# Self-attention with the values as the stationary operand, in column halves, and the division by the softmax sums moved to GpSimd

## The chip, the cores and the metric

The kernel runs on one core of a Trainium2 chip. The metric is the device time of one execution in microseconds (us); lower is better. The engines are named as in the profile: PE (TensorE, its weight loads shown apart as PEld), DVE (VectorE), ACT (ScalarE), POOL (GpSimd).

## The reference

One decoder layer over 4 x 1024 tokens of width 256: self-attention inside segments of 128 tokens, cross-attention to a context of 77 tokens, a mixture of eight experts with a shared one, each followed by a residual and a layer norm. The change touches only the self-attention. Cut to that:

```python
x = seq * rsqrt(mean(seq * seq) + eps) * g
q, k, v = heads(x @ w_qkv.T)                  # 16 heads of 64
q, k = rope(q), rope(k)
# per segment of 128 tokens: 16 memory keys and values per head stand ahead of the 128 own ones
k, v = concat(pm[0], k), concat(pm[1], v)     # 144 keys
scores = where(j - 16 <= i, q @ k.T * 64 ** -0.5, -1e30)
out = softmax(scores) @ v                      # [128 tokens, 16 heads, 64]
x = layernorm(x + out.reshape(...) @ w_out.T)
```

## The kernel before, in words

The 4096 tokens are 32 segments of 128 (four segments make a tile `T` of 512 tokens). The order of all work is written out by hand, as a list of steps that every engine walks through in the same order, doing its own share of each step. `ORDER` is the list for one segment `s`; the steps `g x p r` in it prepare the next segment `s + 1`:

- `x0 x1`: transposes of the input on PE; ACT and DVE split the result into two fp16 parts.
- `p0` to `p5`: the q, k, v projections, six fp16 matmuls of 512 columns each. For `p0` to `p3` DVE multiplies by cosines and sines (three instructions, L1223 to L1226) and POOL adds the two products (`roped`, L1032). For `p4 p5` ACT copies the values to SBUF.
- `r0` to `r3`: four PE transposes each of roped q or k, copied out by ACT.
- `s0` to `s3`: the scores of four heads. PE adds the causal mask by a bf16 matmul (L1107) and multiplies keys and queries of 64 rows (L1111), two heads at a time in the two row halves of the array. The scores have one PSUM slot (`ps_s`). DVE takes the extreme of each row (L1230), ACT takes four exponentials (L1349, one per head), and only then is the slot free for the next `s`.
- `t0` to `t3`: four PE transposes of the probabilities (L1117), copied out by ACT (L1359). `m0 m1` do the same for the 16 memory columns, which POOL first gathers (L1042).
- `a0 a1`, eight heads each: two matmuls with the memory values (L1133), then eight products (L1137) in which the transposed probabilities of a head, 128 x 128, are stationary and its values with a column of ones, 65 columns, stream. The ones column gives the sum of the probabilities. DVE takes its reciprocal (L1239) and multiplies the output by it (L1242, `heads_out`).
- `o0 o1`: four PE transposes each of `heads_out` (L1144), then split in two fp16 parts by ACT (L1363) and DVE (L1210).
- `y0 y1`: the output projection, twelve fp16 matmuls each (L1152); DVE adds the result to the residual (L1250).

All other PSUM results share six slots in turn (`ps_work`); a step that takes a slot waits until its use six before is drained. From tile 1 on, the steps of the cross-attention, norms and router of the tile before (`cross_steps`) are mixed in: each dot in its list `LAYER` takes some of the self-attention's steps. The dots are not even, so of each four segments one is filled densely with cross-attention matmuls, and others hardly (they hold the norm and the router steps, which are DVE work). After segment 31 a second block, `experts`, begins.

Of the kernel before, what the change touches and what calls it, by code (L numbers as in the profile page):

```python
# [53 lines left out]

BEFORE = "w0 x0 x1 g w1 p0 w2 p1 w3 p2 r0 w4 p3 r1 w5 p4 r2 p5 r3 wo".split()
ORDER = "g x0 x1 s0 z1 p0 p1 s1 t0 p2 r0 s2 t1 m0 p3 r1 s3 a0 p4 t2 o0 r2 t3 m1 y0 r3 a1 p5 o1".split()


def segment_steps(s):

    n = s + 1
    for step in BEFORE if s < 0 else ORDER:
# [6 lines left out]
        elif kind in "xpr":  # L69
            if n < SEGS:  # L70
                yield (kind, n, int(k))
        elif kind == "z":
            if s > 0:
                yield ("y", s - 1, 1)
        else:
            yield (kind, s, int(k))
# [49 lines left out]
def attention_steps():  # L126
# [4 lines left out]
    for T in range(TILES):  # L131
# [18 lines left out]
        if T + 1 == TILES:  # L150
            own.append(("y", SEGS - 1, 1))
# [94 lines left out]
USES = {kind: 1 for kind in "x p r t m o y ck cv cb tx cq cs ca cw to co t2 cr kp".split()}  # L246
# [627 lines left out]
def self_attention(nc, c):  # L874
# [6 lines left out]
    with ExitStack() as ctx:  # L881
# [34 lines left out]
        v = sb("v_and_one", [P, 2, H, DH + 1])  # L916
        vm = sb("mem_v_blocks", [P, 2, 8, DH + 1])
# [4 lines left out]
        pmT = sb("mem_probs_transposed", [P, 2, SEG])  # L922
        rc = sb("sum_reciprocal", [P, H])
        o = sb("heads_out", [P, H, DH])
# [23 lines left out]
        s_step = sem("mem_probs_waited")  # L948
# [18 lines left out]
        def _(sp):  # L967
# [5 lines left out]
            def load(T):  # L973
# [3 lines left out]
                if T >= 2:  # L977
# [12 lines left out]
                     (cmask[:, :, :], dram["causal"]), (vm[:, 0, :, :], dram["mem_v"][0]), (vm[:, 1, :, :], dram["mem_v"][1]),  # L990
# [26 lines left out]
        def _(pool):  # L1017
            pool.memset(v[:, :, :, DH:DH + 1], 1.0).then_inc(s_static, 1)
# [8 lines left out]
            for step in ATTENTION:  # L1027
# [9 lines left out]
                elif kind == "s" and step[2] % 2 == 1:  # L1037
                    s, k = step[1:]
                    for p in range(k - 1, k + 1):
                        pool.wait_ge(*rs.done(score(s, p)))  # L1040
                    pool.sem_inc(s_step, 1)
                    pool.tensor_copy(pm[:, 4 * k - 4:4 * k + 4, :], prob[:, 4 * k - 4:4 * k + 4, SEG:NK]).then_inc(s_pm, 1)  # L1042
# [12 lines left out]
        def _(pe):  # L1055
            pe.wait_ge(s_id, 16)
            waited = False
            for step in ATTENTION:
# [38 lines left out]
                if kind == "s":  # L1097
                    cur = s % 2
                    if s == 0 and k == 0:
                        pe.wait_ge(s_small, SMALL)  # L1100
                        pe.wait_ge(s_static, 3)
# [12 lines left out]
                if kind == "t":  # L1114
                    pe.wait_ge(*rs.done(score(s, k)))
# [3 lines left out]
                if kind == "m":  # L1119
                    pe.wait_ge(s_pm, s * 2 + k + 1)  # L1120
                    pe.transpose(at[:, 0:P], pm[:, 8 * k:8 * k + 8, :], ident[:, :]).then_inc(filled, 1)
                if kind == "a":
                    pe.wait_ge(*rw.done(USE["m", s, k]))
                    for h in range(2):
                        pe.wait_ge(*rw.done(USE["t", s, 2 * k + h]))
                    if k == 1:
                        pe.wait_ge(*rw.done(USE["p", s, 5]))
                    else:
# [706 lines left out]
```

## Time and profile before

| | |
|---|---|
| median of 3 runs | 1696.01 us (1692.99 to 1697.75) |
| the profiled execution | 1695.45 us, its span 1693.6 us |
| PE busy | 1507.7 us, 89% of the span |
| DVE, ACT, POOL busy | 56%, 46%, 27% |
| self-attention, first scores to last output projection | 42.21 to 1208 us of the span |

Busy time is the union of an engine's instructions. In a timeline a group of instructions has its start and the time to its modelled end; since matmuls are pipelined, what a group costs a full PE is the distance from its start to the start of the next group. An fp32 matmul stands in the trace as two instructions, an fp32 transpose as one. The trace prints the name `heads_out_transposed_split` as `ads_out_transposed_split`.

### The profile page before, as it was taken

The page shows a single profiled execution, that of the slowest core. Times are in us where ns is not written, and L with a number is a line of the kernel's source. Part 1 is how long each engine was busy: PE and PEld are TensorE (multiplying, and loading weights), DVE is VectorE, ACT ScalarE, POOL GpSimd, SP SyncE. Part 2 cuts the span into 40 slices and gives each one's busy share as a digit, 9 for nine tenths or more (in the row PEclk, how much of TensorE's full clock was granted, in tenths as well). Part 3 has the DMA queues.
Part 4 walks back from the last instruction along what each step waited for, and adds up shares of the span by engine and source line. Part 5 has one row for each costly group of instructions (what it writes and reads, how often), then busy time and mean ns, then how long its engine had stood idle before and what let it go on. Part 6 is the DMA issues. An engine that isn't in the chain of part 4 may idle for free. (4 is left out here: it accounts for less than half of the span.)

```text
span 1693.6 us, 29756 instructions
## 1 busy us (share of the span) xinstructions
PE 1507.7 (89%) x10360; PEld 1094.7 (65%) x10360; DVE 943.3 (56%) x2519; ACT 782.7 (46%) x1853; POOL 464.5 (27%) x440
## 2 busy tenths in 40 slices
PE   3989999999999989988988999998669899999985
PEld 1666676677667667766766676676437677766643
DVE  5555665555666456556656555554236454466465
ACT  3443644554564455444535554454225444444422
POOL 1212422232342223223313322231135042231070
PEclk9998999999999999999999999999689999999988
DMA  6071001001100110110001001100481254344241
GB/s 189 2 248 41 19 20 49 31 20 38 63 20 19 48 33 26 31 62 20 20 19 61 20 19 46 37 10 14 157 305 63 70 186 136 104 146 143 88 134 47
DMA packets 99741, 118.58 MB, mean 70 GB/s; under 512 B 15895, under 2 KB 88132, under 8 KB 99601
## 3 DMA queue, kind: packets, MB, share of 16 engines
q1 hardware_dynamic: 79584, 75.81, 13.8%
q10 hardware_dynamic: 13872, 24.09, 4.4%
q0 software_dynamic: 6144, 16.79, 3.1%
q8 instruction: 91, 1.49, 0.4%
q14 instruction: 50, 0.40, 0.1%
HBM read 64.62 MB, written 52.04 MB: 69 GB/s over the span
## 5 line engine op out<-in xcount | busy, mean ns | idle before, releaser
L1032 POOL TENSOR_TENSOR roped<-rot_cos,rot_sin 128x512 f32<-128x512 f32 x128 | 165.0, 1292 | 534.8 <-DVE rot_sin L1226 534.8
L1089 PE MATMUL ps_work<-w_qkv_split,x_transposed_split 128*128 128x512 f16 x1152 | 288.7, 392 | 22.1 <-DVE x_transposed_split L1205 16.7
L1349 ACT ACTIVATE probs<-ps_s,score_bias 128x144 f32<-128x144 f32 x512 | 153.0, 385 | 282.9 <-DVE score_bias L1230 282.7
L1089 PEld LDWEIGHTS ps_work<-w_qkv_split,x_transposed_split 128*128 128x128 f16 x1152 | 114.7, 102 | 138.8 <-issue 44.2
L1137 PEld LDWEIGHTS ps_work<-v_and_one,probs_transposed 128*128 128x128 f32 x1024 | 120.4, 193 | 21.8 <-issue 21.8
L1137 PE MATMUL ps_work<-v_and_one,probs_transposed 128*128 128x65 f32 x1024 | 129.3, 280 | 0.0
L1223 DVE TENSOR_TENSOR rot_cos<-ps_work,rope_scaled 128x512 f32<-128x512 f32 x128 | 88.0, 688 | 72.8 <-PE ps_work L1089 67.8
L1625 DVE SCALAR_TENSOR_TENSOR silu_gate<-ps_m,silu_gate 128x352 f32<-128x352 f32 (+2 forms) x102 | 57.2, 561 | 117.6 <-PE ps_m L1589 59.6
L535 POOL TENSOR_TENSOR x_scores<-x_scores,x_max 128x1232 f32<-128x1232 f32 x32 | 72.3, 2260 | 169.8 <-DVE x_max L717 169.8
L1230 DVE TENSOR_REDUCE score_bias<-ps_s 128x4 f32<-128x576 f32 x128 | 96.3, 753 | 37.7 <-PE ps_s L1111 36.9
L1152 PE MATMUL ps_work<-w_out_split,ads_out_transposed_split 128*128 128x256 f16 x768 | 99.4, 282 | 20.1 <-DVE ads_out_transposed_split L1210 19.5
L1210 DVE SCALAR_TENSOR_TENSOR ads_out_transposed_split<-ps_work,ads_out_transposed_split 128x512 f16<-128x512 f32 x64 | 44.2, 691 | 127.4 <-ACT ads_out_transposed_split L1363 127.4
L1525 POOL DMA_INDIRECT x_scores<-values_by_expert,pair_place x64 | 62.0, 968 | 179.1 <-DMA values_by_expert<-pairs_out 128.2
L1334 ACT ACTIVATE v_and_one<-ps_work,rms_reciprocal 128x512 f32<-128x512 f32 x64 | 44.0, 688 | 139.3 <-PE ps_work L1089 139.3
L1714 ACT ACTIVATE silu_gate<-ps_m 128x352 f32<-128x352 f32 (+2 forms) x102 | 50.3, 493 | 109.9 <-PE ps_m L1552 72.3
L1111 PE MATMUL ps_s<-k_transposed,q_transposed 64*128 64x144 f32 x1024 | 100.9, 317 | 0.0
L1152 PEld LDWEIGHTS ps_work<-w_out_split,ads_out_transposed_split 128*128 128x128 f16 x768 | 75.0, 101 | 38.6 <-issue 23.7
L1608 PE MATMUL ps_m<-w_down_split,x_then_y 128*128 (+1 forms) x702 | 90.9, 274 | 5.5 <-DVE pairs_transposed_split L1658 4.1
L1111 PEld LDWEIGHTS ps_s<-k_transposed,q_transposed 64*128 64x128 f32 x1024 | 72.6, 192 | 31.7 <-issue 31.7
L1589 PE MATMUL ps_m<-w_gate_split,pairs_transposed_split 128*128 x468 | 82.7, 313 | 7.3 <-ACT pairs_out L1753 5.6
L1589 PE MATMUL ps_m<-w_up_split,pairs_transposed_split 128*128 x468 | 83.3, 315 | 1.9 <-DVE x_then_y L1667 1.7
L1359 ACT COPY probs_transposed<-ps_work 128x512 f32<-128x512 f32 x128 | 77.0, 602 | 16.9 <-PE ps_work L1117 16.9
(232 smaller groups left out, 3070.2 us busy)
## 6 DMA issues: line engine op xcount, KB each, us to landing
expert_split<-expert_weights_split ACTq DMA_DIRECT2D x27, 384.0 KB, 2.6
tokens_by_expert<-zero_rows SPq DMA_DIRECT2D x2, 4992.0 KB, 25.7
x_then_y<-tokens_by_expert SPq DMA_DIRECT2D x78, 128.0 KB
values_by_expert<-pairs_out SPq DMA_DIRECT2D x78, 128.0 KB
x_then_y<-in_x SPq DMA_DIRECT2D x8, 512.0 KB, 4.4
x_rows<-x_heads_then_x SPq DMA_DIRECT2D x8, 512.0 KB, 2.8
x_split_rows<-x_transposed_split SPq DMA_DIRECT2D x8, 512.0 KB, 3.0
x_split_loaded<-x_split_rows SPq DMA_DIRECT2D x8, 512.0 KB, 6.6
```

The lines of the kernel that those rows point to most:

```text
L535: pool.tensor_tensor(x, x, bcast(c.mx[:, t % 2, :].rearrange("p (g h) -> p g h", g=KD), 3, NCTX), ALU.subtract).then_inc(c.s_sub, 1)
L1032: pool.tensor_tensor(roped[:, k, :, :].rearrange("p h (s j) -> p s h j", s=2), rot_a[:, k % 2, :].rearrange("p (s h j) -> p s h j", s=2, h=8),
L1089: ins = pe.matmul(at, xT[:, zx, h, :], wqkv[:, zw, h, ch * 512:(ch + 1) * 512], start=(h == 0 and z == 0), stop=(h == KD - 1 and z == 2))
L1111: ins = pe.matmul(ps_s[:, z, p * NK:(p + 1) * NK], qT[half, cur, 2 * k + p, :], kt[half, cur, 2 * k + p, :], start=False, stop=(p == 1))
L1137: ins = pe.matmul(out[h][:, j * (DH + 1):(j + 1) * (DH + 1)], pT[:, head, :], v[:, s % 2, head, :], start=False, stop=(j == 3))
L1152: ins = pe.matmul(at[:, 0:D], oT[:, zo, 4 * k + j, :], wo[:, zw, 4 * k + j, :], start=(j == 0 and z == 0), stop=(j == 3 and z == 2))
L1223: dve.tensor_tensor(rot_a[:, k % 2, :].rearrange("p (q j) -> p q j", q=16), at.rearrange("p (q j) -> p q j", q=16), bcast(cos, 1, 16), ALU ...
L1230: dve.tensor_reduce(nm[:, 4 * k:4 * k + 4].rearrange("p (h z) -> p z h", z=2), ps_s[:, :, 0:2 * NK].rearrange("p z (h k) -> p z h k", h=2) ...
L1349: ins = act.activation(prob[:, 4 * k + h, :], ps_s[:, h % 2, (h // 2) * NK:(h // 2 + 1) * NK], ACT.Exp, bias=nm[:, 4 * k + h:4 * k + h + 1 ...
L1359: act.copy(pT[:, 4 * k:4 * k + 4, :], at.rearrange("p (h t) -> p h t", h=4)).then_inc(drained, 1)
L1589: ins = pe.matmul(ps_m[:, u % 4, 0:I], xq[:, q % 2, zx, k, :], w_e, start=(k == 0 and p == 0), stop=(k == KD - 1 and p == 2))
L1608: ins = pe.matmul(at[:, 0:D], hQ[0:m, q % 2, zh, n * P:(n + 1) * P], w_t, start=(n == 0 and p == 0), stop=(n == len(IT) - 1 and p == 2))
```

## The change

- The values lose their column of ones and become the stationary operand: 128 keys x 64 columns per head. The transposed probabilities, 128 columns, stream. The output comes out transposed, 64 rows per head: an even head goes to partitions 0 to 63 of the PSUM slot, the odd one to 64 to 127, in turn (`e`). The memory values are stationary too (64 rows, 128 columns, two heads at once).
- So the output transposes (`o0 o1`) and `heads_out` are gone; ACT and DVE split the PSUM result directly. `a0` and `a1` become one step `a0` with all 16 heads and two slots.
- The sums come from the exponentials (`accum_out`), DVE takes their reciprocals from SBUF, and POOL multiplies the probabilities of four heads, and their memory columns, by them before they are transposed: a new step `n0` to `n3`. `t` now waits for `n`.
- The order within a segment changes. `y0` and `y1` both run in the next segment.

```diff
-ORDER = "g x0 x1 s0 z1 p0 p1 s1 t0 p2 r0 s2 t1 m0 p3 r1 s3 a0 p4 t2 o0 r2 t3 m1 y0 r3 a1 p5 o1".split()
+ORDER = "g x0 x1 s0 z0 p0 n0 s1 z1 p1 t0 n1 s2 r0 p2 t1 n2 s3 m0 r1 p3 t2 n3 p4 r2 t3 m1 r3 p5 a0".split()
...
-                    pool.tensor_copy(pm[:, 4 * k - 4:4 * k + 4, :], prob[:, 4 * k - 4:4 * k + 4, SEG:NK]).then_inc(s_pm, 1)
+                elif kind == "n":
+                    s, k = step[1:]
+                    heads = slice(4 * k, 4 * k + 4)
+                    pool.wait_ge(s_recip, s * 4 + k + 1)
+                    pool.tensor_tensor(prob[:, heads, 0:SEG], prob[:, heads, 0:SEG], bcast(rc[:, heads], 2, SEG), ALU.mult
+                                       ).then_inc(s_norm, 1)
+                    pool.tensor_tensor(pm[:, heads, :], prob[:, heads, SEG:NK], bcast(rc[:, heads], 2, MEM), ALU.mult
+                                       ).then_inc(s_pm, 1)
...
                 if kind == "t":
-                    pe.wait_ge(*rs.done(score(s, k)))
+                    pe.wait_ge(s_norm, s * 4 + k + 1)
...
+                    for n in range(4):
+                        g, j = divmod(n, 2)
+                        for z in range(2):
+                            half = slice(64 * z, 64 * z + 64)
+                            pe.matmul(out[z][:, n, :], vm[half, g, 4 * z + 2 * j:4 * z + 2 * j + 2, :], pmT[half, g, :],
+                                      start=(n == 0), stop=False)
+                    for z in range(2):
+                        for n in range(4):
+                            g, j = divmod(n, 2)
+                            if j == 0:
+                                pe.wait_ge(*rw.done(USE["t", s, 2 * g + z]))
+                            for e in range(2):
+                                head = 8 * g + 4 * z + 2 * j + e
+                                ins = pe.matmul(out[z][64 * e:64 * e + 64, n, :], v[:, s % 2, head, :], pT[:, head, :],
+                                                start=False, stop=(n == 3))
+                        ins.then_inc(rw.filled[(use + z) % c.slots], 1)
-                if kind == "o":
-                    for h in range(2):
-                        pe.wait_ge(*rw.done(USE["a", s, k] + h))
-                    for j in range(4):
-                        ins = pe.transpose(at[:, j * P:(j + 1) * P], o[:, 8 * k + 2 * j:8 * k + 2 * j + 2, :], ident[:, :])
-                    ins.then_inc(filled, 1)
...
+                if kind == "n":
+                    s, k = step[1:]
+                    heads = slice(4 * k, 4 * k + 4)
+                    dve.wait_ge(*rs.done(score(s, k)))
+                    dve.reciprocal(rc[:, heads], sums[:, heads]).then_inc(s_recip, 1)
...
-                                             ACT.Exp, bias=nm[:, 4 * k + h:4 * k + h + 1], scale=-1.0)
+                                             ACT.Exp, bias=nm[:, 4 * k + h:4 * k + h + 1], scale=-1.0,
+                                             accum_out=sums[:, 4 * k + h:4 * k + h + 1])
```

PE before, in a segment of tile 0 (no cross-attention mixed in), from the last scores `s3` to the end of the segment: `a0 p4 t2 o0 r2 t3 m1 y0 r3 a1 p5 o1`.

```order
L1111 MATMUL ps_s<-k_transposed,q_transposed 128x144 x4
L1133 MATMUL ps_work<-mem_v_blocks,mem_probs_transposed 128x260 x2
L1137 MATMUL ps_work<-v_and_one,probs_transposed 128x65 x8
L1089 MATMUL ps_work<-w_qkv_split,x_transposed_split 128x512 x6
L1117 MATMUL ps_work<-identity,probs 128x128 x4
L1144 MATMUL ps_work<-identity,heads_out 128x128 x4
L1095 MATMUL ps_work<-identity,roped 128x128 x4
L1117 MATMUL ps_work<-identity,probs 128x128 x4
L1121 MATMUL ps_work<-identity,mem_probs 128x128
L1152 MATMUL ps_work<-w_out_split,heads_out_transposed_split 128x256 x12
L1095 MATMUL ps_work<-identity,roped 128x128 x4
L1133 MATMUL ps_work<-mem_v_blocks,mem_probs_transposed 128x260 x2
```

PE of the change at the same place, from `s3` on: `m0 r1 p3 t2 p4 r2 t3 m1 r3 p5 a0`.

```order
L1113 MATMUL ps_s<-k_transposed,q_transposed 128x144 x4
L1123 MATMUL ps_work<-identity,mem_probs 128x128
L1097 MATMUL ps_work<-identity,roped 128x128 x4
L1091 MATMUL ps_work<-w_qkv_split,x_transposed_split 128x512 x6
L1119 MATMUL ps_work<-identity,probs 128x128 x4
L1091 MATMUL ps_work<-w_qkv_split,x_transposed_split 128x512 x6
L1097 MATMUL ps_work<-identity,roped 128x128 x4
L1119 MATMUL ps_work<-identity,probs 128x128 x4
L1123 MATMUL ps_work<-identity,mem_probs 128x128
L1097 MATMUL ps_work<-identity,roped 128x128 x4
L1091 MATMUL ps_work<-w_qkv_split,x_transposed_split 128x512 x6
L1133 MATMUL ps_work<-mem_probs_transposed,mem_v_blocks 128x128 x8
```

The product with the values (L1142, 16 matmuls of 64 x 128) follows behind the last row; it stands once per segment instead of twice, the `L1144` transposes are gone, and only one projection, one roped transpose and one projection separate `s3` from `t2` and `t2` from `t3`.

POOL before, in the same segments: the additions of `roped` and the gathering of the memory columns.

```order
L1032 TENSOR_TENSOR roped<-rot_cos,rot_sin 128x2x8x32 x6
L1042 COPY mem_probs<-probs 128x128
L1032 TENSOR_TENSOR roped<-rot_cos,rot_sin 128x2x8x32 x2
L1042 COPY mem_probs<-probs 128x128
L1032 TENSOR_TENSOR roped<-rot_cos,rot_sin 128x2x8x32 x2
```

POOL of the change there:

```order
L1032 TENSOR_TENSOR roped<-rot_cos,rot_sin 128x2x8x32 x5
L1041 TENSOR_TENSOR probs<-probs,sum_reciprocal 128x4x128
L1043 TENSOR_TENSOR mem_probs<-probs,sum_reciprocal 128x64
L1032 TENSOR_TENSOR roped<-rot_cos,rot_sin 128x2x8x32
L1041 TENSOR_TENSOR probs<-probs,sum_reciprocal 128x4x128
L1043 TENSOR_TENSOR mem_probs<-probs,sum_reciprocal 128x64
```

Behind each addition there now stand a multiplication of 4 x 128 columns and one of 64, and the addition of step `p` stands ahead of the multiplication of step `n` that follows it.

## Rows read from the trace of the kernel before

**Rows 1.** The page: busy time and share of each engine.

```profile
PE 1507.7 (89%) x10360; PEld 1094.7 (65%) x10360; DVE 943.3 (56%) x2519; ACT 782.7 (46%) x1853; POOL 464.5 (27%) x440
```

**Rows 2.** Windows, one segment each; busy: PE, PEld, DVE, ACT, POOL; clock, DMA.

```profile
67.82:93.79 25.97, 24.67 (x186) 17.57 (x184) 12.98 (x31) 12.55 (x37) 5.63 (x6) 1.00 0.00 1
...
342.51:381.23 38.72, 38.72 (x274) 29.34 (x273) 25.21 (x56) 20.22 (x47) 13.83 (x10) 1.00 0.07 21
...
418.65:454.26 35.61, 31.72 (x235) 23.22 (x232) 22.59 (x79) 19.26 (x49) 9.37 (x9) 1.00 0.30 95
454.26:484.52 30.26, 28.46 (x206) 20.14 (x204) 19.05 (x63) 17.32 (x45) 9.84 (x11) 1.00 0.07 22
1170.82:1208.00 37.18, 27.67 (x168) 20.41 (x165) 11.58 (x39) 13.76 (x36) 2.89 (x4) 0.74 0.08 29
```

**Rows 3.** Waits of PE, 154 to 1208 us: total, times, longest.

```profile
PE ps_s L1107 <- ACT probs L1349: 16.8, 10, 4.1
PE ps_work L1152 <- DVE ads_out_transposed_split L1210: 15.2, 18, 2.7
```

**Rows 4.** Timeline of PE, one segment: start, time to end, line, count, wait.

```profile
80.20 0.41 PE L1107 MATMUL ps_s<-causal_mask,identity_bf 128*128 128x288 bf16 x2
80.54 0.76 PE L1111 MATMUL ps_s<-k_transposed,q_transposed 64*128 64x144 f32 x8
81.13 0.60 PE L1133 MATMUL ps_work<-mem_v_blocks,mem_probs_transposed 64*128 64x260 f32 x4
81.67 2.00 PE L1137 MATMUL ps_work<-v_and_one,probs_transposed 128*128 128x65 f32 x16
83.50 1.46 PE L1089 MATMUL ps_work<-w_qkv_split,x_transposed_split 128*128 128x512 f16 x6
84.80 0.60 PE L1117 MATMUL ps_work<-identity,probs 128*128 128x128 f32 x4
85.23 0.60 PE L1144 MATMUL ps_work<-identity,heads_out 128*128 128x128 f32 x4
...
89.36 0.71 PE L1133 MATMUL ps_work<-mem_v_blocks,mem_probs_transposed 64*128 64x260 f32 x4
...
91.84 0.38 PE L1089 MATMUL ps_work<-w_qkv_split,x_transposed_split 128*128 128x512 f16 x1
```

**Rows 5.** Timeline of PE, instructions that start in 205.20 to 205.26.

```profile
205.21 0.39 PE L1111 MATMUL ps_s<-k_transposed,q_transposed 64*128 64x144 f32 x2
```

**Rows 6.** Timeline of DVE, the same segment as rows 4.

```profile
79.96 0.69 DVE L1223 TENSOR_TENSOR rot_cos<-ps_work,rope_scaled 128x512 f32<-128x512 f32 x1 [1.22 <-PE ps_work L1089]
80.57 0.41 DVE L1225 TENSOR_TENSOR rot_sin<-ps_work,rope_scaled 128x256 f32<-128x256 f32 x1
80.90 0.41 DVE L1226 TENSOR_TENSOR rot_sin<-ps_work,rope_scaled 128x256 f32<-128x256 f32 x1
81.35 0.76 DVE L1230 TENSOR_REDUCE score_bias<-ps_s 128x4 f32<-128x576 f32 x1
```

**Rows 7.** Timeline of POOL, the same segment.

```profile
73.70 2.52 POOL L1032 TENSOR_TENSOR roped<-rot_cos,rot_sin 128x512 f32<-128x512 f32 x2 [15.90 <-DVE rot_sin L1226]
76.92 0.29 POOL L1042 COPY mem_probs<-probs 128x128 f32<-128x128 f32 x1 [0.71 <-issue]
```

**Rows 8.** The page's groups: a POOL operation with broadcast operand, DVE reciprocals.

```profile
L535 POOL TENSOR_TENSOR x_scores<-x_scores,x_max 128x1232 f32<-128x1232 f32 x32 | 72.3, 2260 | 169.8 <-DVE x_max L717 169.8
...
L1239 DVE RECIPROCAL sum_reciprocal<-ps_work 128x4 f32<-128x4 f32 x128 | 22.4, 180 | 100.1 <-PE ps_work L1137 99.9
```

**Rows 9.** Timeline of ACT, the same segment: a sum read out, and four exponentials.

```profile
77.11 0.45 ACT L1313 ACTIVATE x_squared<-x_then_y 128x256 f32<-128x256 f32 x1
77.43 0.23 ACT L1313 ACTIVATION_READ_ACCUMULATOR x_squared<-x_then_y 128x1 f32 x1
77.52 0.62 ACT L1343 ACTIVATE q_transposed<-ps_work 128x512 f32<-128x512 f32 x1
...
82.14 1.19 ACT L1349 ACTIVATE probs<-ps_s,score_bias 128x144 f32<-128x144 f32 x4 [1.04 <-DVE score_bias L1230]
```

More of the change, by code:

```diff
@@ L73, in segment_steps @@
             if s > 0:
-                yield ("y", s - 1, 1)
+                yield ("y", s - 1, int(k))
         else:
@@ L245 @@
 RSQRT_STEPS = 12
-USES = {kind: 1 for kind in "x p r t m o y ck cv cb tx cq cs ca cw to co t2 cr kp".split()}
+USES = {kind: 1 for kind in "x p r t m y ck cv cb tx cq cs ca cw to co t2 cr kp".split()}
 USES["a"] = 2
@@ L1130, in _ @@
-                    out = [c.slot(use + h)[:, 0:4 * (DH + 1)] for h in range(2)]
-                    for h in range(2):
-                        half = slice(64 * h, 64 * h + 64)
-                        pe.matmul(out[h], pmT[half, k, :], vm[half, k, 4 * h:4 * h + 4, :], start=True, stop=False)
-                    for h in range(2):
-                        for j in range(4):
-                            head = 8 * k + 4 * h + j
-                            ins = pe.matmul(out[h][:, j * (DH + 1):(j + 1) * (DH + 1)], pT[:, head, :], v[:, s % 2, head, :],
-                                            start=False, stop=(j == 3))
-                        ins.then_inc(rw.filled[(use + h) % c.slots], 1)
@@ new lines, in _ @@
+                    out = [c.slot(use + z).rearrange("p (n t) -> p n t", n=4) for z in range(2)]
+                    for n in range(4):
[14 more added lines that the diff above has]
+                        ins.then_inc(rw.filled[(use + z) % c.slots], 1)
@@ L1359, in _ @@
                     act.copy(pT[:, 4 * k:4 * k + 4, :], at.rearrange("p (h t) -> p h t", h=4)).then_inc(drained, 1)
-                if kind == "o":
-                    s, k = step[1:]
-                    act.wait_ge(*rw.full(use))
-                    act.activation(oT[:, 0, 4 * k:4 * k + 4, :], at.rearrange("p (j t) -> p j t", j=4),
-                                   ACT.Copy, scale=OUT_X).then_inc(s_ohi, 1)
+                if kind == "a":
+                    s = step[1]
+                    for z in range(2):
+                        act.wait_ge(*rw.full(use + z))
+                        act.activation(oT[:, 0, 4 * z:4 * z + 4, :], c.slot(use + z).rearrange("p (n t) -> p n t", n=4),
+                                       ACT.Copy, scale=OUT_X).then_inc(s_ohi, 1)
 def experts(nc, c, out):
```

60 lines of the change are left out of this document (20 added, 40 removed).

## The prediction

> **What bounds the kernel now.** I read the page first: PE is busy 89% of the span, DVE 56%, ACT 46%, POOL 27% [rows 1]. The page is a mean over two blocks, and the change touches only the first, so I then took windows of one segment each [rows 2]. Tile 0, where nothing else is mixed in: the segment from 67.82 to 93.79 us takes 25.97 us, PE is busy 24.67 of it. In tile 2 the segment that holds most of the cross-attention (342.51) takes 38.72 us and PE has not one gap. Two that hold mostly norm and router steps (418.65, 454.26) take 35.61 and 30.26 us with 3.89 and 1.80 us of PE idle. The clock is 1.00 in all. So PE's own work bounds the dense segments; the light ones are PE's work plus a few waits. The last segment (1170.82) is another case: nothing is left to prepare, PE is busy 27.67 of 37.18 us and its clock is 0.74, so it follows a chain of waits. The waits list [rows 3] says which waits exist from tile 1 on: the score slot freed by ACT's exponentials (16.8 us in 10 waits) and the output projection behind DVE's split (15.2 us in 18). Both are small beside 1054 us. Whatever shortens PE's work per segment counts, unless it comes back as a wait. There are 32 segments.
>
> **What PE saves.** Distances from start to start [rows 4]: four fp32 transposes cost 0.43 us (84.80 to 85.23), so 0.108 us per instruction that streams 128 fp32 columns. `a0` costs 81.13 to 83.50 = 2.37 us, `a1` 89.36 to 91.84 = 2.48 us, together 4.85. `o0 o1` are eight transposes, 0.86. In all 5.7 us per segment go.
>
> In `a`, the 16 instructions of L1137 take 1.83 us, 0.114 each, though they stream 65 columns, half of a transpose: what they pay for is loading 128 columns of probabilities as weights. The new form streams 128 columns against 64 columns of weights. Its 32 instructions would cost 32 x 0.108 = 3.46 us one after the other, and half of it, 1.73, if the two column halves work at the same time. No row before shows column halves. The nearest are the row halves of the scores: two matmuls start together at 205.21 [rows 5], and eight instructions of 144 columns take 0.59 us (80.54 to 81.13) where one after the other they would take 8 x 0.108 x 144/128 = 0.97 and in perfect pairs 0.49. The 0.1 left over is the price of going into the mode. L1133 says the same on the way out: 4 instructions of 260 columns, 0.88 in a row, 0.44 in pairs, measured 0.54. So I take pairs: 1.73 us. The memory values become 16 instructions of 128 columns in row-half pairs, 8 x 0.108 = 0.86. Changes of mode: in, from row to column halves, out, each 0.1 to 0.2, and `s3` now has its own way out: 0.6. Sum 3.2. **PE saves 5.7 - 3.2 = 2.5 us per segment**; without overlap of the column halves 0.8.
>
> The Trainium skill (TensorEngine Tiling (Array Packing), Key Properties) says that a change of tiling mode drains the engine, which speaks against a step with one more mode. The 0.1 us on entry and exit above is what the trace has for it; one extra switch is at most 0.2 x 32 = 6 us, and it is in the 3.2.
>
> **What the other engines get.** ACT: each of 512 exponentials gets a read-out of its sum. The trace has such a read-out, 0.23 us long, and the next instruction starts 0.09 behind its start [rows 9]. So four exponentials, 1.19 us, become about 1.55 (4 x 0.09), at most 1.19 + 4 x 0.23 = 2.1. That is 16 x 0.09 = 1.4 us of ACT per segment, beside 12.55 busy of 25.97: no bound. DVE loses the multiplication of L1242 and keeps a reciprocal of 0.18 us [rows 8]: less than before. POOL gets four multiplications of 512 columns and four of 64. Its 512-column addition takes 1.26 us (2.52 for two) [rows 7]; by the broadcast form, 2260 ns for 1232 columns [rows 8], 512 would take 0.94. I take 1.26, the same size and two SBUF operands; with 0.25 for the small one (0.29 for 128 columns, rows 7), and without the two gathers, POOL goes from 5.63 to 5.63 + 6.0 - 0.6 = 11 us of 26. Not a bound in throughput, but now inside the chain to PE.
>
> The Trainium skill (GPSIMD Engine Reference, Performance versus the Vector engine) puts a two-input operation at about 2.6 cycles an element at 1.2 GHz and calls GpSimd the wrong engine for elementwise work: 1.1 us for 512 elements. The row, 1.26, is a little worse; by the Trainium skill's figure the waits below would each be 0.15 shorter.
>
> **Which waits arise.** I follow one light segment by the new order. Three numbers: a score step costs PE 0.93 us (80.20 to 81.13) plus the way out, 1.03; a projection 1.30; four transposes 0.43 [rows 4]. From the end of scores to DVE 0.22 us (81.13 to 81.35), reduction 0.76, exponentials 1.55 [rows 6, 9]: the slot is free 2.55 us after `s`. The chain that matters is that on DVE and POOL the rotations and the addition of step `p` stand ahead of the reciprocal and multiplication of step `n`. From the end of `p_k`: 0.2 to DVE, rotations 1.35 (79.96 to 81.31) [rows 6], addition 1.26, multiplication 1.26, hand-overs 0.1 = 4.15 us until `t_k` may start.
> - `s1` behind `y0 p0` (2.6 us) against 2.55, but DVE reduces `s0` only behind the split of the second half of `a0` and of `x`: wait 0.4.
> - `t0` behind `p0`: `s1 y1 p1` = 3.6 plus that 0.4: wait 0.15.
> - `t1` behind `p1`: `t0 s2 r0 p2` = 3.2: wait 0.9.
> - `t2` behind `p2`: `t1 s3 m0 r1 p3` = 3.3 plus the 0.9: none.
> - `t3` behind `p3`: `t2 p4 r2` = 2.2: wait 1.95.
>
> Together 3.4 us. The 1.3 us of waits before (25.97 - 24.67, all on DVE's split of the output) go, as `y0` now has `x0 x1 s0` ahead of it. Light segment without anything mixed in: 24.67 - 2.5 + 3.4 = 25.6 against 25.97: -0.4. A dense segment has some 13 us of other PE work among these steps, which covers most of it: I leave 0.4 of waits, net -2.1. Half-filled: waits 1.2, net -1.3. Light ones of tiles 1 to 7: some filler, but also norm and router steps on DVE ahead of the rotations, so waits that grow by 2.0, net -0.5. The last segment has no projections to cover anything: the readouts and four multiplications lie in its chain, partly against `o` that goes; I take +2.
>
> **Sum.** 4 x -0.4 - 7 x 2.1 - 7 x 1.3 - 13 x 0.5 + 2 = -30 us. On the profiled execution that is 1695.45 - 30 = 1665; the median shown, 1696.01, lies 0.6 above it, so 1666. The expert block starts when the first one ends and shifts with it.
>
> **Rivals.**
> - **The column halves don't overlap** (fp32, two full-height streams at once; nothing in the trace shows it, the row halves share no partitions). This is the case on the other side, and the one where the change doesn't do what it is built for. Price 1.73 us x 32 = 55, so 1666 + 55 = 1721, slower. It decides from the point where a pair costs more than 0.108 + 30/(32 x 16) = 0.167 us. For it: no row. Against it: the row halves [rows 5]. Chance 0.15.
> - **The wait on POOL eats the saving.** Each of `t1`, `t3` and in part `t0`, `t2` moves one for one with the multiplication: about 3 x d in the 18 light segments and 1 x d in the 14 others, 68 us per us. At 1.7 us instead of 1.26 the gain is gone: 1696. With the read-out at 0.23 too (score slot 0.5 later, twice a segment) it would be about 1710. For it: POOL is in order, in the dense segments the 2.26 us subtraction [rows 8] stands in the same queue. Against: 0.94 by the broadcast form. Chance 0.17, centre 1700.
> - **Mixed-in work covers the waits.** Then all 32 segments save about 2.5: 80 us less, with the waits of rows 3 in part gone: 1616, or 1628 if tile 0 and the last segment don't follow. For it: 1054 us of the block hold 28 segments with filler. Against: the light segments have 2 to 4 us of idle already. Chance 0.13.
> - My forecast, 1640 to 1690: 0.55.
>
> **How the numbers follow.** Predicted 1666, the likeliest case. The range takes in its own (1640 to 1690), most of the covered case and half of the POOL case: 1628 to 1706; outside it lie the missing overlap and the ends of the other two, 0.2. Within 0.3% (5 us) is about what a measurement of this kernel tells from no change. Faster by more: 0.55 + 0.13 + 0.03 = 0.71. Same: 0.08, from the POOL case. Slower: 0.15 and 0.06 of it = 0.21.
>
> **What the profile after would show.** Right: the matmuls with the values start in pairs, and from the first memory-value matmul to the next step is 3 to 3.3 us; L1144's transposes gone; PE busy per light segment near 22.2; PE waits at the transposes of the probabilities with POOL named, longest at `t3`, near 2 us; POOL multiplications at 0.94 to 1.3 us; a read-out behind each exponential. Wrong: product with the values at 3.4 us per segment or more; POOL multiplications above 1.7; waits at the transposes in the dense segments as large as in tile 0; or PE's granted clock below 1.00 in stretches where it was 1.00, because of the new waits.

## The result and the profile after

The changed kernel takes 1707.31 us (median of 20 runs, 1699.17 to 1716.69); the kernel before, run beside it on the same chip, 1700.38 (20 runs, 1689.09 to 1708.86). The ratio is 1.0053 with a 95% interval of 1.0034 to 1.0072: slower by half a per cent. The forecast was 1666 us, with a range that ended at 1706. It had the wrong sign: a saving of 30 us was expected.

The profiled execution of the changed kernel has a span of 1705.2 us against 1693.6. Its page answers to [rows 1]:

```profile
PE 1443.2 (85%) x10360; PEld 1029.4 (60%) x10360; DVE 909.0 (53%) x2391; ACT 838.0 (49%) x2365; POOL 610.6 (36%) x631
```

PE has 64.5 us less to do and the span is still longer. The place is read from one window over segments 4 to 30, from the first scores of segment 4 to the first scores of segment 31 (columns as in [rows 2]). First the kernel before, then the changed one:

```profile
154.02:1170.82 1016.80, 947.18 (x6565) 698.00 (x6564) 597.99 (x1621) 503.16 (x1210) 289.50 (x256) 0.97 0.10 30
```

```profile
149.93:1185.08 1035.15, 900.53 (x6566) 648.32 (x6564) 570.19 (x1516) 550.31 (x1642) 411.83 (x418) 0.95 0.09 30
```

The stretch grew by 18.35 us. PE is busy 46.65 us less, but idle 134.62 us instead of 69.62, so 65.0 more, and its clock fell from 0.97 to 0.95. The ends went the other way. Tile 0 begins 0.4 us earlier and takes 108.1 instead of 111.8 us (154.02 - 42.21; the first scores now stand at 41.79). The last segment ends earlier too. The last output projection of the kernel before, then that of the changed one, which holds both halves:

```profile
1204.89 2.72 PE L1152 MATMUL ps_work<-w_out_split,ads_out_transposed_split 128*128 128x256 f16 x12 [1.57 <-DVE ads_out_transposed_split L1210]
```

```profile
1212.99 2.78 PE L1151 MATMUL ps_work<-w_out_split,ads_out_transposed_split 128*128 128x256 f16 x24 [0.71 <-DVE ads_out_transposed_split L1235]
```

From its first scores to this end the last segment takes 1207.61 - 1170.82 = 36.8 us before and 1215.77 - 1185.08 = 30.7 now. What stands behind it to the end of the span, the expert block, takes 3.4 us longer (489.4 against 486.0); no run here was made to explain that.

What PE waits for, 150 to 1208 us, against [rows 3]:

```profile
PE ps_work L1119 <- POOL probs L1041: 74.6, 47, 3.9
PE ps_work L621 <- ACT x_probs_transposed L856: 19.2, 10, 3.3
PE ps_s L1109 <- ACT probs L1343: 15.8, 19, 1.9
```

The waits for DVE's split (15.2 us) are gone. A new one, the transposes of the probabilities behind POOL's division, is five times that. Three segments, answering to the first, second and fourth of [rows 2]:

```profile
66.96:91.80 24.84, 22.36 (x187) 15.00 (x185) 11.37 (x28) 14.35 (x53) 10.05 (x12) 1.00 0.00 1
335.06:380.44 45.38, 38.43 (x273) 28.36 (x272) 23.31 (x52) 22.16 (x63) 18.40 (x16) 0.96 0.06 18
...
453.62:486.14 32.52, 26.39 (x206) 17.70 (x204) 20.54 (x59) 19.21 (x61) 14.18 (x17) 1.00 0.06 18
```

The segment with nothing mixed in takes 1.13 us less. The dense segment 9, which had no gap in PE, went from 38.72 to 45.38 us and has 6.95 us of gaps. The light segment 12 went from 30.26 to 32.52; its gaps grew from 1.80 to 6.13 us. Segment 5, dense too, fell from 38.06 to 36.82, so it isn't density by itself.

PE where the product with the values begins, in tile 0, against [rows 4]:

```profile
63.69 1.16 PE L1133 MATMUL ps_work<-mem_probs_transposed,mem_v_blocks 64*128 64x128 f32 x16
64.78 1.97 PE L1142 MATMUL ps_work<-probs_transposed,values 128*64 128x128 f32 x32
66.68 0.44 PE L1081 MATMUL ps_work<-identity,x_then_y 128*128 128x128 f32 x2
```

The group costs 66.68 - 63.69 = 2.99 us, and the product itself 1.90. One by one, its 32 instructions start in pairs: 64.782 and 64.789, then 0.109 us later the next pair of 0.007 us distance, and so on to 66.471 and 66.478. The two column halves work at the same time. The page's groups, against [rows 8] and [rows 9]:

```profile
L1343 ACT ACTIVATE probs<-ps_s,score_bias 128x144 f32<-128x144 f32 x512 | 187.7, 380 | 263.2 <-DVE score_bias L1223 262.8
...
L1119 PE MATMUL ps_work<-identity,probs 128*128 128x128 f32 x512 | 84.0, 289 | 85.1 <-POOL probs L1041 84.8
...
L1041 POOL TENSOR_TENSOR probs<-probs,sum_reciprocal 128x512 f32<-128x512 f32 x128 | 133.1, 1040 | 49.1 <-DVE sum_reciprocal L1230 49.1
...
L1343 ACT ACTIVATION_READ_ACCUMULATOR probs<-ps_s,score_bias 128x1 f32 x512 | 104.9, 205 | 0.0
```

POOL's multiplication takes 1.04 us. It isn't slow; it starts late. The longest wait of segment 9 shows why. PE, then POOL, then DVE of the changed kernel:

```profile
363.63 0.60 PE L1097 MATMUL ps_work<-identity,roped 128*128 128x128 f32 x4
368.13 1.09 PE L1119 MATMUL ps_work<-identity,probs 128*128 128x128 f32 x4 [3.90 <-POOL probs L1041]
369.01 1.06 PE L609 MATMUL ps_work<-identity,x_scores 128*128 128x128 f32 x4
```

```profile
362.05 1.26 POOL L1032 TENSOR_TENSOR roped<-rot_cos,rot_sin 128x512 f32<-128x512 f32 x1 [4.80 <-DVE rot_sin L1219]
364.74 2.25 POOL L536 TENSOR_TENSOR x_scores<-x_scores,x_max 128x1232 f32<-128x1232 f32 x1 [1.43 <-DVE x_max L718]
366.95 1.04 POOL L1041 TENSOR_TENSOR probs<-probs,sum_reciprocal 128x512 f32<-128x512 f32 x1
```

```profile
363.23 1.44 DVE L718 TENSOR_REDUCE x_max<-x_scores 128x16 f32<-128x1232 f32 x1 [0.48 <-DVE x_scores L713]
364.58 0.17 DVE L1230 RECIPROCAL sum_reciprocal<-probs_sum 128x4 f32<-128x4 f32 x1
```

Read backwards: `t3` needs the multiplication, which ends at 367.99. It stood behind the cross-attention's subtraction, 2.25 us long, on POOL. That stood behind a reduction of 1.44 us on DVE, and the reciprocal stood behind that same reduction. The mixed-in work doesn't cover the wait; it is what makes it. The four transposes behind the wait cost 0.88 us from start to start (368.13 to 369.01), twice the 0.43 of [rows 4]: the clock fell to 1.2 GHz during the gap. Windows of the changed kernel across the gap:

```profile
365.00:370.00 5.00, 1.87 (x9) 1.90 (x10) 0.00 (x0) 0.64 (x2) 3.23 (x3) 0.79 0.01 3
370.00:375.00 5.00, 5.00 (x44) 3.79 (x44) 0.48 (x1) 3.42 (x6) 0.00 (x0) 0.87 0.00 0
```

### The profile page after: what moved, and what is told of

Its sections match the earlier page's. It is cut to its first block and busy times, and to the rows that moved or that the text cites. A ratio compares the mean times of both kernels' runs of the same rounds, so it can differ in the third digit from the quotient of the medians.

```text
span 1705.2 us, 30104 instructions
## 1 busy us (share of the span) xinstructions
PE 1443.2 (85%) x10360; PEld 1029.4 (60%) x10360; DVE 909.0 (53%) x2391; ACT 838.0 (49%) x2365; POOL 610.6 (36%) x631
## 3 DMA queue, kind: packets, MB, share of 16 engines
q8 instruction: 91, 1.49, 0.4%
## 5 line engine op out<-in xcount | busy, mean ns | idle before, releaser
L1091 PE MATMUL ps_work<-w_qkv_split,x_transposed_split 128*128 128x512 f16 x1152 | 296.2, 395 | 26.3 <-DVE x_transposed_split L1204 17.7
L1343 ACT ACTIVATE probs<-ps_s,score_bias 128x144 f32<-128x144 f32 x512 | 187.7, 380 | 263.2 <-DVE score_bias L1223 262.8
L1119 PE MATMUL ps_work<-identity,probs 128*128 128x128 f32 x512 | 84.0, 289 | 85.1 <-POOL probs L1041 84.8
L1041 POOL TENSOR_TENSOR probs<-probs,sum_reciprocal 128x512 f32<-128x512 f32 x128 | 133.1, 1040 | 49.1 <-DVE sum_reciprocal L1230 49.1
L1119 PEld LDWEIGHTS ps_work<-identity,probs 128*128 128x128 f32 x512 | 61.2, 147 | 117.4 <-issue 111.3
L1343 ACT ACTIVATION_READ_ACCUMULATOR probs<-ps_s,score_bias 128x1 f32 x512 | 104.9, 205 | 0.0
L621 PE MATMUL ps_work<-ctx_v_blocks,x_probs_transposed 128*128 128x136 f32 x560 | 81.3, 307 | 19.2 <-ACT x_probs_transposed L856 19.2
L621 PEld LDWEIGHTS ps_work<-ctx_v_blocks,x_probs_transposed 128*128 128x128 f32 x560 | 77.0, 214 | 24.2 <-issue 23.2
## 6 DMA issues: line engine op xcount, KB each, us to landing
tokens_by_expert<-zero_rows SPq DMA_DIRECT2D x2, 4992.0 KB, 25.6
```

The costliest lines, as they stand in the source:

```text
L621: ins = pe.matmul(at[:, g * OG:(g + 1) * OG], c.pT[:, t % 2, g * NCH + ch, :], c.vbd[:, g, ch, :], start=(ch == 0), stop=(ch == NCH - 1))
L1041: pool.tensor_tensor(prob[:, heads, 0:SEG], prob[:, heads, 0:SEG], bcast(rc[:, heads], 2, SEG), ALU.mult).then_inc(s_norm, 1)
L1091: ins = pe.matmul(at, xT[:, zx, h, :], wqkv[:, zw, h, ch * 512:(ch + 1) * 512], start=(h == 0 and z == 0), stop=(h == KD - 1 and z == 2))
L1119: ins = pe.transpose(at[:, h * P:(h + 1) * P], prob[:, 4 * k + h, 0:SEG], ident[:, :])
L1343: ins = act.activation(prob[:, 4 * k + h, :], ps_s[:, h % 2, (h // 2) * NK:(h // 2 + 1) * NK], ACT.Exp, bias=nm[:, 4 * k + h:4 * k + h + 1 ...
```

## The experiments

My theory from the two traces: PE saves what was forecast, but `t` now hangs on two queues in which cross-attention work and step `p` stand ahead, and the gaps also cost clock. The rivals: the division costs too much wherever it stands; POOL is the wrong engine for it; the read-outs of the sums slow ACT; the column halves don't overlap and PE saves less than it seems. Ratios are to the kernel before, with 95% intervals; the changed kernel is 1.0053.

**Without the division ahead of `t`.** The multiplication of the 512 columns is left out, so the result is not divided by its sums, and `t` waits for the exponentials only.

```diff
-                    pool.tensor_tensor(prob[:, heads, 0:SEG], prob[:, heads, 0:SEG], bcast(rc[:, heads], 2, SEG), ALU.mult
-                                       ).then_inc(s_norm, 1)
...
-                    pe.wait_ge(s_norm, s * 4 + k + 1)
+                    pe.wait_ge(*rs.done(score(s, k)))
```

> The changed kernel without the division of the 128 own columns of the probabilities: POOL's 512-column multiplication is left out and the transposes wait for the exponentials alone (POOL still multiplies the memory columns). Everything else, the order too, stays. Queue theory (the saving on PE is real, 85 us of waits at the transposes and some 15 us of lower clock behind them eat it): the time falls by 75 to 100 us against the changed kernel, to about 0.945 to 0.96 of the kernel before; waits at L1119 below 10 us. Read-out theory (ACT's longer exponentials hold the queues): little changes at the transposes, the time falls by less than 20 us. Order theory (the new order of steps costs it, whatever the chain): less than 20 us too.

Measured 1652.36 us, 0.9702 (0.9645 to 0.9759), 3.5% below the changed kernel. Three of its waits:

```profile
PE ps_s L1107 <- ACT probs L1341: 27.0, 29, 2.0
PE ps_work L621 <- ACT x_probs_transposed L856: 23.2, 12, 5.9
PE ps_work L1121 <- POOL mem_probs L1041: 21.8, 16, 3.9
```

The division and the wait for it are what made the change lose: some 60 us hang on them. That is less than the 75 to 100 expected. Part of the 84.8 us came back elsewhere, as waits for the memory columns, which POOL still divides, and for the score slot (27.0 us against 17.3 in the changed kernel, over the whole span).

**The division on DVE.**

```diff
+                    dve.wait_ge(s_recip, s * 4 + k + 1)
+                    dve.tensor_tensor(prob[:, heads, 0:SEG], prob[:, heads, 0:SEG], bcast(rc[:, heads], 2, SEG), ALU.mult
+                                      ).then_inc(s_norm, 1)
```

> The changed kernel with the 512-column multiplication on DVE, directly behind its reciprocal; POOL keeps the memory columns. Queue theory: POOL's queue (the addition, the 2.25 us subtraction, the weight conversion) drops out of the chain, DVE's stays and gets 128 x about 0.6 us more: waits at the transposes fall from 85 to 20 to 45 us, the time is 0.97 to 0.99 of the kernel before. If the chain is late because of DVE's queue rather than POOL's, the waits stay above 60 us and the time stays at 1.00 or above. Read-out theory: no change beyond 5 us.

Measured 1736.9 us, 1.0199 (1.0140 to 1.0258): a miss, on the wrong side. DVE, then POOL, of this kernel in tile 0, and its waits:

```profile
74.44 0.17 DVE L1228 RECIPROCAL sum_reciprocal<-probs_sum 128x4 f32<-128x4 f32 x1
74.64 1.77 DVE L1230 TENSOR_TENSOR probs<-probs,sum_reciprocal 128x512 f32<-128x512 f32 x1
76.33 0.74 DVE L1221 TENSOR_REDUCE score_bias<-ps_s 128x4 f32<-128x576 f32 x1
```

```profile
74.60 1.27 POOL L1032 TENSOR_TENSOR roped<-rot_cos,rot_sin 128x512 f32<-128x512 f32 x1 [10.99 <-DVE rot_sin L1217]
```

```profile
L1230 DVE TENSOR_TENSOR probs<-probs,sum_reciprocal x128: 691/1488/2756, 47.6 to 1238.7; 128x512 f32<-128x512 f32 x128
```

```profile
PE ps_work L1117 <- DVE probs L1230: 57.8, 35, 4.7
PE ps_s L1107 <- ACT probs L1344: 55.0, 53, 2.4
```

At its shortest the multiplication takes 0.69 us on DVE; its median is 1.49 and its longest 2.76 (the three numbers of the row are shortest, median and longest, in ns). Here it starts 0.04 us behind POOL's addition and takes 1.77: it is held until the addition ends at 75.87, and then does its own work. While held it blocks the next reduction of scores, and the score slot with it: 55.0 us. The Trainium skill (SBUF — State Buffer, Who interferes with whom) says that a DVE instruction with two SBUF inputs contends with a GpSimd instruction that reads SBUF, that only the port pair that they share causes contention, as an exclusive lock, and that the order of issue decides who blocks. The trace agrees: POOL's addition began first, at 74.60, and DVE was held to its end. POOL isn't the wrong engine in this order of steps; DVE beside it is worse. With `n` ahead of `p` the division wasn't tried on DVE.

**`n` ahead of `p`.** Only the order of the list: a segment's division no longer stands behind the next projection's rotation and addition on DVE and POOL.

```diff
-ORDER = "g x0 x1 s0 z0 p0 n0 s1 z1 p1 t0 n1 s2 r0 p2 t1 n2 s3 m0 r1 p3 t2 n3 p4 r2 t3 m1 r3 p5 a0".split()
+ORDER = "g x0 x1 s0 z0 n0 p0 s1 z1 n1 p1 t0 s2 r0 n2 p2 t1 s3 m0 r1 n3 p3 t2 p4 r2 t3 m1 r3 p5 a0".split()
```

> The changed kernel with each step n ahead of the projection it stood behind: on DVE the reciprocal comes before the three rotations, on POOL the multiplication before the addition. Queue theory: the chain loses 1.35 us of rotations and 1.26 us of addition, in the segments without mixed-in work the waits at the transposes vanish, where the subtraction stands in between they stay: waits 30 to 50 us, time 0.975 to 0.99 of before. Against it: DVE may now stand idle before the reciprocal until the exponentials are done and the rotations come later. Read-out and order theory: within 10 us of the changed kernel.

Measured 1659.52 us, 0.9753 (0.9691 to 0.9814), and again in five rounds:

> The kernel with the steps n ahead of the steps p once more, in five rounds and beside the two that follow. Expected 0.975 of the kernel before again, 0.970 to 0.981, if the gain is that of the order; nearer 0.99 if the first measurement was lucky.

Measured 1659.09 us, 0.9785 (0.9752 to 0.9818). It beats both kernels. Segments 4 to 30, segment 9 and two of the waits (whole span) of the second run, then segments 4 to 30 of the first:

```profile
146.33:1135.44 989.11, 880.53 (x6567) 630.15 (x6564) 569.03 (x1516) 546.26 (x1642) 412.74 (x418) 0.97 0.10 31
```

```profile
323.99:362.28 38.29, 36.49 (x273) 26.86 (x272) 23.24 (x52) 21.75 (x63) 18.55 (x16) 1.00 0.07 22
```

```profile
PE ps_work L1119 <- POOL probs L1041: 11.6, 9, 2.9
PE ps_work L1097 <- POOL roped L1032: 11.5, 12, 2.9
```

```profile
147.82:1142.28 994.46, 885.77 (x6565) 634.88 (x6564) 568.38 (x1513) 547.09 (x1642) 413.12 (x418) 0.96 0.10 31
```

All instructions are those of the changed kernel. The waits at `t` fell from 84.8 to 11.6 us. The price is 11.5 us of waits for `roped`, now the later of the two on POOL, where the changed kernel had none, and waits that grew elsewhere: for the score slot from 17.3 to 26.9 us, in the cross-attention for its transposed probabilities from 19.2 to 25.4. So of the 73 us saved at `t`, only part shows in the idle time. With the clock at 0.97 as before, PE is busy 880.53 against 947.18 us: 66.65 us over 27 segments, **2.47 us each**. Against the changed kernel PE is idle 26.0 us less (108.58 against 134.62) and busy 20.0 us less for the same work. The first run has the same idle time, 108.69 us, and is busy 14.8 us less. So the second number depends on the execution, 15 to 20 us; that it is the clock, the table further down shows.

**Without the read-outs of the sums.** The exponentials write no sums; the reciprocals are taken of a constant 64, so the result is not divided by its sums.

```diff
+            pool.memset(sums[:, :], 64.0)
...
-                                             ACT.Exp, bias=nm[:, 4 * k + h:4 * k + h + 1], scale=-1.0,
-                                             accum_out=sums[:, 4 * k + h:4 * k + h + 1])
+                                             ACT.Exp, bias=nm[:, 4 * k + h:4 * k + h + 1], scale=-1.0)
```

> The changed kernel without the sums: the exponentials have no read-out, the reciprocals are taken of a constant (so the division is by a constant). Queue theory: ACT gives the scores 0.35 us earlier, a tenth of the chain: 5 to 20 us faster than the changed kernel. Read-out theory: most of the lost gain comes back, 40 us or more.

Measured 1689.06 us, 0.9949 (0.9916 to 0.9982): 1.0% below the changed kernel, some 18 us. The read-outs cost that, but the waits at `t` didn't shrink (88.6 us); those for the score slot did, 17.3 to 9.0 (all over the whole span).

**The subtraction behind the division on POOL.** Where a cross-attention subtraction stands between `p` and `n` in POOL's queue, nine places in all, it runs behind `n`; the other engines keep their order.

```diff
+        if step[0] == "n" or step[0] in ("p", "tx", "t2", "ca", "ce"):
+            out += [step] + late if step[0] == "n" else late + [step]
+            late = []
+        elif step[0] == "cs" and step[3] == 3:
+            late.append(step)
...
-            for step in ATTENTION:
+            for step in pool_order(ATTENTION):
```

> The changed kernel with one thing moved on POOL: where the cross-attention's 2.25 us subtraction stands directly ahead of a multiplication of step n (9 of 28 places: steps cs 0 3, 1 0, 1 2, 2 3, 3 0, 3 2, 4 3, 5 0, 5 2), it goes directly behind it. Queue theory: the transposes of segments 6, 9, 14, 17, 22 and 25 get their probabilities up to 2.25 us earlier; their waits, 3.4 to 3.9 us each, fall to 1.5 to 2, in all 10 to 20 us with the clock, minus what the later subtraction costs the cross-attention: 5 to 20 us faster than the changed kernel. DVE-queue theory (the reciprocal is what is late): no change there.

Measured 1693.95 us, 0.9992 (0.9963 to 1.0021), 0.6% below the changed kernel. The wait of 3.90 us in segment 9 became 1.79, that of 3.77 in segment 6 became 1.65. So the 2.25 us subtraction was in those waits and isn't all of them. Segments 4 to 30:

```profile
148.61:1173.78 1025.17, 906.99 (x6567) 651.88 (x6564) 573.06 (x1516) 549.76 (x1642) 411.96 (x418) 0.95 0.09 30
```

PE is idle 16.4 us less than in the changed kernel (118.18) and busy 6.5 us more with the same work: the clock took back part.

**The halves in turn.** All even heads of a slot, then all odd ones. Among the 16 matmuls of a segment the column half then changes three times instead of fifteen.

```diff
-                            for e in range(2):
...
+                        for e in range(2):
+                            for n in range(4):
```

> The changed kernel with the 32 instructions with the values in another order: per slot all even heads first, then all odd ones, so that consecutive matmuls use the same column half. Overlap theory: the group costs 3.4 us instead of 1.9 (32 x 0.108), 1.5 us more in each of 32 segments, 40 to 50 us slower than the changed kernel, 1.03 of before. If the halves do not overlap in the changed kernel, or overlap whatever the order, nothing changes.

Measured 1730.67 us, 1.0182 (1.0142 to 1.0223), 1.3% above the changed kernel, less than expected. PE of this kernel at the same place in tile 0:

```profile
64.94 2.57 PE L1142 MATMUL ps_work<-probs_transposed,values 128*64 128x128 f32 x32
67.44 0.33 PE L1081 MATMUL ps_work<-identity,x_then_y 128*128 128x128 f32 x1
```

2.50 us against 1.90, 0.6 us per segment or 19 of the 22 us. In turn, an instruction costs 0.078 us, alternating 0.059, and one that fills all columns 0.108. The halves do overlap. Why it costs less than 0.108 when in turn, the starts of the single instructions tell. Each half gets a block of eight at a time. The blocks start at 64.94, 65.43, 65.93 and 66.42, 0.49 us apart, where eight in a row would take 0.87; the first four and the last four instructions run alone. So in turn the blocks still overlap at their ends, and only part of the overlap was taken away.

**The long waits filled.** Twelve matmuls of 512 fp16 columns, whose result nobody reads, ahead of the wait at the nine longest places. They take the place of idling and add nothing to what is computed.

```diff
+LONG_WAITS = {(6, 0), (14, 0), (8, 2), (16, 2), (24, 2), (9, 3), (17, 3), (25, 3), (28, 3)}
...
+                    if (s, k) in LONG_WAITS:
+                        for _ in range(12):
+                            pe.matmul(at, wqkv[:, 0, 0, 0:P], wqkv[:, 0, 0, 0:512], start=True, stop=True)
```

> The changed kernel with 12 unused fp16 matmuls of 512 columns (2.6 us) ahead of the wait for the probabilities in the nine places where it is longest, 3.0 to 3.9 us (segment and step: 6 0, 14 0, 8 2, 16 2, 24 2, 9 3, 17 3, 25 3, 28 3). They lie inside the wait, so by themselves they cost nothing. Clock theory (the granted clock falls in and behind these waits, and PE's next 3 to 7 us at 1.2 GHz are part of the loss): the clock stays at 1.00 there and the time falls by 8 to 20 us against the changed kernel. If the lower clock costs nothing because the next steps wait anyway: within 4 us.

Measured 1689.42 us, 0.996 (0.9939 to 0.9981): 0.9% below the changed kernel, some 16 us, with more work on PE and nothing changed on any other engine. Segments 4 to 30:

```profile
148.73:1160.23 1011.50, 900.67 (x6674) 638.49 (x6672) 570.34 (x1516) 549.07 (x1642) 411.71 (x418) 0.98 0.10 31
```

Busy is 900.67 us, as much as in the changed kernel, though 108 matmuls of at least 0.215 us each (23 us) were added. The rest of the work took that much less, at a clock of 0.98. So a gap also costs through the clock. (This execution, 1678.74 us, is the fastest of the ten; by the medians the gain is the 16 us.)

**The gains together.** `n` ahead of `p`; POOL's subtraction behind `n`, which in this order moves it at four places only; and `r1` between `s2` and `s3`.

> Step n ahead of its projection as in the run with n first, POOL's subtraction and weight conversion behind n where they stand directly ahead of it (4 places), and r1 between s2 and s3 so that PE has 0.44 us more work while the score slot is busy. Queue theory: a little faster than n first, 1645 to 1658 us, waits at the mask matmul (27 us in the run with n first) fall to 15.

Measured 1681.1 us, 0.9895 (0.9859 to 0.993): slower than the first of the three alone, a miss. The two others were then tried apart, each on top of `n` ahead of `p`.

```diff
-ORDER = "g x0 x1 s0 z0 n0 p0 s1 z1 n1 p1 t0 s2 r0 n2 p2 t1 s3 m0 r1 n3 p3 t2 p4 r2 t3 m1 r3 p5 a0".split()
+ORDER = "g x0 x1 s0 z0 n0 p0 s1 z1 n1 p1 t0 s2 r0 n2 p2 t1 r1 s3 m0 n3 p3 t2 p4 r2 t3 m1 r3 p5 a0".split()
```

The subtraction alone:

> The order with n ahead of p, and on POOL the subtraction of the cross-attention scores behind the next n (the first of the two edits by which the slow combination differed from the fast one). If the POOL edit cost the time (the scores' subtraction comes late and the cross-attention transposes wait, 14.3 us in the combination), this run is near 0.985 to 0.99 of before and the third near 0.975. If the moved r1 cost it, this one is at or below 0.975.

Measured 1671.5 us, 0.9856 (0.9826 to 0.9885). `r1` alone:

> The order with n ahead of p, and only r1 moved to stand between s2 and s3, POOL's queue as it was. If r1 standing there costs time (it is the transposes of projections whose rotation and POOL addition have then had one step less), waits on POOL's roped grow and the run is 0.985 to 0.99 of before; if it only puts cover under the wait of s3 for ACT's exponentials, 0.968 to 0.975.

Measured 1667.46 us, 0.9835 (0.9805 to 0.9865). Each costs by itself, 0.7% and 0.5%, and together they make the loss. Segments 4 to 30, first with the subtraction moved, then with `r1` moved:

```profile
146.86:1154.89 1008.03, 892.83 (x6567) 641.04 (x6564) 568.48 (x1516) 548.11 (x1642) 412.94 (x418) 0.96 0.10 31
```

```profile
150.12:1150.16 1000.04, 892.20 (x6566) 641.64 (x6564) 568.79 (x1513) 546.47 (x1642) 412.87 (x418) 0.96 0.10 31
```

With `r1` moved PE is idle 107.84 us, as in the best kernel (108.58). It is busy 11.7 us more with the same work. The largest piece, 4.8 us, is in one segment, segment 4, in the best kernel and in this one:

```profile
146.33:180.14 33.81, 27.81 (x207) 18.05 (x204) 20.42 (x59) 19.09 (x61) 14.19 (x17) 0.95 0.06 18
```

```profile
150.12:188.78 38.66, 32.57 (x205) 22.09 (x204) 20.19 (x56) 19.17 (x61) 14.18 (x17) 0.82 0.05 14
```

The gaps are 6.0 and 6.1 us, the clock 0.95 and 0.82, the difference 4.85 us. Single executions differ as well, though: in the first run of the best kernel the same segment took 36.13 us at a clock of 0.88, and its busy time over the stretch is 5.2 us above that of the second. That much of the 11.7 us may be the execution. The rest goes with a clock that all runs show: its mean is 0.952 to 0.962 in the ten executions of the best kernel, 0.947 to 0.952 in the five with `r1` moved. With the subtraction moved it is both: 6.6 us more idle, and 12.3 more busy. The cross-attention's transposes, which need the subtraction, wait 12.0 us instead of 4.2: what was moved back has someone who waits for it too.

## Why the prediction was wrong

**What held.** PE's saving of 2.5 us per segment: 2.47 measured where the clock is as before. The product with the values at 1.73 us: 1.90. The whole group with its changes of mode at 3.2: 2.99 to the next step. The column halves overlap, so the rival of 1721 us falls. POOL's multiplication at 1.26: 1.04, and by the Trainium skill's figure (GPSIMD Engine Reference, Performance versus the Vector engine), 1.1, I should have been nearer. With the right duration my sum, at its own 68 us per us, would have come out 15 us lower and missed by more. Tile 0's busy time of 22.2: 22.36. The segment with nothing mixed in came out at 24.84 us instead of 25.6, with its longest wait at `t3`, 1.71 instead of 1.95.

**The step that failed** is "A dense segment has some 13 us of other PE work among these steps, which covers most of it: I leave 0.4 of waits", and with it the waits of the light segments, "waits that grow by 2.0". I counted the mixed-in work as cover on PE and left out that the same steps stand on DVE and POOL ahead of the reciprocal and the multiplication. Segment 9 has 6.95 us of gaps instead of 0.4; segment 12's grew by 4.3 instead of 2.0. Segment 5, dense as well, has 1.65. Over segments 4 to 30 the forecast had waits growing by 7 x 0.4 + 7 x 1.2 + 13 x 2.0 = 37 us; they grew by 65, so 28 us too little.

**A term that was missing** is the clock. The sum held PE's saving at 27 x 2.5 = 67.5 us, but only 46.65 came, because the same work ran 20 us longer at the lower clock. The best order gives 15 to 20 us back with no instruction changed, and in the filled waits the same work took 23 us less. The trace records which of the two clock levels, 1.2 or 2.4 GHz, was granted when. Four transposes cost twice as much at 1.2 (0.88 against 0.43 us), so half of the busy time at that level is an estimate of what the clock cost. Segments 4 to 30, in us:

| kernel | PE busy | of it at 1.2 GHz | busy less half of that |
|---|---|---|---|
| before | 947.2 | 50.4 | 922.0 |
| changed | 900.5 | 94.6 | 853.2 |
| `n` ahead of `p`, first run | 885.8 | 63.6 | 854.0 |
| `n` ahead of `p`, second run | 880.5 | 52.1 | 854.5 |
| subtraction behind `n` | 907.0 | 107.6 | 853.2 |
| `n` first and `r1` moved | 892.2 | 80.4 | 852.0 |

Below the first row the work is the same, and the last column is the same within 2.5 us: the clock makes nearly the whole difference in busy time between these orders. Against the kernel before the column is 67.5 to 70 us lower, 2.5 to 2.6 per segment. I had named a falling clock as a sign of being wrong and priced it at nothing. 28 and 21 us are the whole error in this stretch: -30.3 forecast, +18.35 measured.

**Smaller misses.** The range doesn't fit the chances: with half of the POOL case and most of the covered case inside, some 0.27 lies outside 1628 to 1706, not 0.2. "No bound" for ACT's read-outs was right for throughput and wrong for the time: without them the kernel is some 18 us faster, through the score slot and what queues behind it on ACT. My sum had the read-outs in the slot's 2.55 us but gave them no price of their own. Tile 0 saved 3.7 us instead of 1.6. The last segment took 6.1 us less where I took +2. The expert block, which I had only shift, took 3.4 us more.

**The rivals.** "The wait on POOL eats the saving", 1700 with an end at 1710 and a chance of 0.17, is where the time came out. Its line for it, that POOL is in order and the 2.26 us subtraction stands in the same queue, was the cause in part; its price was not, since it made the time hang on how long a multiplication takes (1.7 us) and not on when it may start. "Mixed-in work covers the waits" is refuted in the very segments it relied on. The order with `n` ahead of `p`, which I didn't forecast, ends at 0.9785, near what I had claimed for the change.

## What to carry to other kernels

Where steps are filled in from another stage, follow them on every engine: work that covers a wait on the tensor engine lengthens it if the same steps stand in the queue of the engine that is waited for. Put the operation that someone waits for ahead of the one that nobody waits for yet, and look for who waits for what was moved back. Price a gap on the tensor engine at more than its length: here a change that added 65 us of gaps lost some 20 us more to the clock behind them.

## What the hardware showed unexpectedly

A DVE instruction with two SBUF inputs stands still until a running POOL operation ends. In the changed kernel two tiny operations of the norm chain, DVE and then POOL:

```profile
315.62 0.16 DVE L325 TENSOR_TENSOR ln_tmp_b<-ln_rstd 128x4 f32<-128x4 f32 x1
315.81 1.60 DVE L326 SCALAR_TENSOR_TENSOR ln_tmp_b<-ln_tmp_b,ln_tmp_a 128x4 f32<-128x4 f32 x1
317.45 1.18 DVE L327 SCALAR_TENSOR_TENSOR ln_rstd<-ln_tmp_b,ln_rstd 128x4 f32<-128x4 f32 x1
```

```profile
315.76 1.64 POOL L1047 TENSOR_TENSOR expert_weights_split<-expert_weights,expert_weights_split 128x768 f16<-128x768 f32 x1 [2.85 <-ACT expert_weights L1319]
317.36 1.26 POOL L1032 TENSOR_TENSOR roped<-rot_cos,rot_sin 128x512 f32<-128x512 f32 x1
```

Each of the two, 0.16 us at the median, ends with the POOL operation beside it, at 317.41 and 318.63. The reciprocal for `t2` of segment 8 stands behind them, and PE waits 3.42 us there. Neither POOL operation is new with the change: in the kernel before, the same two lines of the norm chain have a median of 0.16 us too and a longest of 1.52 and 1.20. The change didn't bring this waiting in; it put the reciprocal, and so PE, behind it.

The clock doesn't follow the idle time alone: two orders with 108 us of gaps each ran the same work in 880.5 and 892.2 us, and the first of them in 885.8 in another execution. What in the pattern of gaps decides it stays open. So does how much of the read-outs' 18 us is the clock.
